# MLP additions behind the first product on VectorE, second preparation piece of a slot behind TensorE's output product, first theta ahead of the last additions

### Which function is being tuned?

```python
x = x + 0.5 * ffn(layernorm(x))          # two _layer calls, weights of layer 0 and 1
x = x + attn(layernorm(x))
x = x + 0.5 * ffn(layernorm(x))          # the same two layers again

def _layer(x, ...):                      # 8 heads of 64, window 64
    h = shift_token(x)                   # second half of the channels comes from the token before
    q, k, v = split(h @ wqkv)
    q, k = rotary_xpos(l2norm(q) * qs, l2norm(k) * ksc)
    x = x + local_attention(q, k, v) @ wo
    h = layernorm(shift_token(x)) * lg + lb
    a, g = split(h @ w1 + b1)            # 341 columns each
    return x + (a * gelu(g)) @ w2 + b2

def attn(x, ...):
    q, k, v = x @ Wq.T + bq, x @ Wk.T + bk, x @ Wv.T + bv
    qk = q @ k.T
    theta = 0.5 + 0.2 * sigmoid(qk) + 0.15 * tanh(qk) + 0.1 * relu(qk)
    return softmax(theta) @ v @ Wo.T + bo
```

### What does the change do?

VectorE's MLP slot takes `residual` of the group two back behind the slot's first `product` in place of ahead of `norms` and that product. TensorE's MLP slot makes `combine` ahead of the second preparation piece of the slot in place of behind it. In VectorE's global slots -1 and 0 the last two `residual` calls stand behind the theta of the slot's query (only slot 0 has one) in place of ahead of it.

```diff
@@ VectorE, mlp_slot
                 if u := group_at(L, g + 1):
                     centre(u)
-                if u := group_at(L, g - 2):
-                    residual(u)
                 if fills(L, g) and (u := tile_at(L + 1, g - NG + 2)):
                     norms(u)
                 product(t, 0)
+                if u := group_at(L, g - 2):
+                    residual(u)
                 product(t, 1)
@@ VectorE
             def global_slot(k):
-                if k <= 0:
-                    residual(group_at(DEPTH - 1, NG - 1 + k))
                 if t := query_at(k - 3):
...
                     nc.vector.tensor_scalar(bias_top[:, q:q + 1], top[:, q:q + 1], -0.1, None,
                                             ALU.mult).then_inc(bias_ready, 1)
+                if k <= 0:
+                    residual(group_at(DEPTH - 1, NG - 1 + k))
                 for n, kind, i in next_pieces(k):
                     prepare(n, kind, i)
@@ TensorE, mlp_slot
                     project_v(u)
+                combine(group_at(L, g - 1))
                 if len(pieces) > 1:
                     prepare(0, *pieces[1])
-                combine(group_at(L, g - 1))
```

### What did one profiled run look like?

The page is one execution under the profiler, slowest core; times in us unless marked ns, Lnnn a source line. Parts: engine busy times, 40 slices in busy tenths (PEclk is TensorE's granted clock), DMA queues, the critical chain, the costliest instruction groups (busy, mean ns, idle before and its releaser), DMA issues.

```text
span 3060.3 us, 84552 instructions
## 1 busy us (share of the span) xinstructions
PE 2986.1 (98%) x30773; PEld 2157.1 (70%) x30773; DVE 2588.4 (85%) x5526; ACT 2093.9 (68%) x5016; POOL 1748.7 (57%) x1158
## 2 busy tenths in 40 slices
PE   7999999999999999989999799999999999999999
PEld 4777777667777777656777577777766677777765
DVE  7999998668888888858999699999866788888866
ACT  4777777436777777328889477777753677777742
POOL 8888886125666665541000688888721566666610
PEclk9999999999999999999999899999999999999999
DMA  5222222102222232100000122222320122222221
GB/s 131 50 50 52 51 57 63 45 18 48 51 49 52 50 64 60 41 1 1 1 1 1 24 52 52 51 51 56 65 52 14 43 50 52 50 52 58 57 49 42
DMA packets 311515, 138.26 MB, mean 45 GB/s; under 512 B 225897, under 2 KB 276546, under 8 KB 311106
## 3 DMA queue, kind: packets, MB, share of 16 engines
q1 hardware_dynamic: 311106, 132.84, 19.9%
HBM read 28.13 MB, written 19.66 MB: 16 GB/s over the span
## 4 chain that ended last, share of the span: by engine, by line
PE 90%; DVE 4%; issue 2%; POOL 2%; ACT 1%; SPq 0%; DMA 0%; DVEq 0%; ACTq 0%; POOLq 0%
PE psum L1264 14%; PE psum L1139 11%; PE psum L1238 8%; PE psum L1285 7%; PE psum L1296 7%; PE psum L1316 7%; PE psum L1194 6%; PE psum L1165 5%; PE psum L1226 5%; PE psum L1330 3%; PE psum L1346 3%; PE psum L1529 3%; PE psum L1505 3%; PE psum L1184 3%; PE psum L1515 2%
## 5 line engine op out<-in xcount | busy, mean ns | idle before, releaser
L491 POOL TENSOR_TENSOR rnorm<-ssq_floor,neg_half 128x16 f32<-128x16 f32 x256 | 750.7, 2932 | 491.0 <-DVE qkr L813 486.2
L566 ACT ACTIVATE shared<-psum,neg_max 128x128 f32<-128x128 f32 x2048 | 596.6, 397 | 39.8 <-DVE neg_max L789 39.8
L496 POOL TENSOR_TENSOR qk_cos<-qk_cos,qk_sin 128x1024 f32<-128x1024 f32 x256 | 607.3, 2372 | 0.0
L1264 PE MATMUL psum<-wqkv,hT 128*128 128x512 f32 x1024 | 532.2, 603 | 17.7 <-DVE qk_sin L775 9.5
L587 ACT COPY shared<-psum 128x512 f32<-128x512 f32 x256 | 150.3, 587 | 435.0 <-PE psum L1226 435.0
L775 DVE TENSOR_TENSOR qk_sin<-psum,sin 128x512 f32<-128x512 f32 x512 | 350.5, 685 | 97.9 <-ACT sq L573 96.6
L780 DVE TENSOR_TENSOR qk_cos<-psum,cos 128x512 f32<-128x512 f32 x512 | 350.6, 685 | 78.6 <-ACT sq L573 78.4
L625 ACT ACTIVATE shared<-psum,b1g 128x512 f32<-128x512 f32 (+1 forms) x192 | 131.7, 686 | 355.2 <-PE psum L1139 352.0
L1139 PE MATMUL psum<-shared,w1g 128*128 128x512 f32 (+1 forms) x768 | 347.2, 595 | 5.4 <-DVE shared L879 4.0
L573 ACT ACTIVATE sq<-psum 128x512 f32<-128x512 f32 x512 | 334.6, 654 | 25.2 <-PE psum L1264 25.2
L1296 PEld LDWEIGHTS psum<-wo,shared 128*128 128x128 f32 x2048 | 267.5, 191 | 115.7 <-issue 115.0
(11 more groups left out here) (132 smaller groups left out, 6382.5 us busy)
## 6 DMA issues: line engine op xcount, KB each, us to landing
vprev<-v SPq DMA_DIRECT2D x512, 130.0 KB, 2.3
token_blocks<-blocks SPq DMA_DIRECT2D x236, 64.0 KB, 1.6
hT<-token_blocks SPq DMA_DIRECT2D x944, 16.0 KB, 1.8
shared<-Y SPq DMA_DIRECT2D x32, 256.0 KB
shared<-Y SPq DMA_DIRECT2D x32, 224.0 KB
out<-X SPq DMA_DIRECT2D x8, 512.0 KB, 3.2
X<-in_L_attn_x SPq DMA_DIRECT2D x7, 512.0 KB, 6.5
wqkv<-in_L_ffn_wqkv SPq DMA_DIRECT2D x4, 512.0 KB, 3.9
```

The costliest lines, as they stand in the source:

```text
L491: nc.gpsimd.tensor_tensor(rnorm[:], ssq_floor[:], neg_half[:], ALU.pow).then_inc(rnorm_ready, 1)
L496: nc.gpsimd.tensor_tensor(both, both, qk_sin[:, t.m % 2, :], ALU.add).then_inc(sum_ready, 1)
L566: last = nc.scalar.activation(probs[:, c * P:(c + 1) * P], bank(3 + i, (c % 4) * P, (c % 4 + 1) * P), ACT.Exp, bias=neg_max[:, c:c + 1])
L1264: nc.tensor.matmul(bank(i), hT[:, t.m * P:(t.m + 1) * P], wqkv[:, i * INNER:(i + 1) * INNER], start=True, stop=True).then_inc(qk_psum, 1)
```

### What were the times without the change?

| what | value |
|---|---|
| median of 3 runs | 3062.69 us (3058.3 to 3063.12) |
| profiled execution | 3062.09 us, span 3060.3 us, granted clock 0.993 |
| TensorE (PE) busy | 2986.1 us, 98% of the span |
| VectorE (DVE) busy | 2588.4 us, 85% |
| ScalarE (ACT) busy | 2093.9 us, 68% |
| GpSimd (POOL) busy | 1748.7 us, 57% |
| chain that ended last | PE 90%, DVE 4%, issue 2%, POOL 2%, ACT 1% |
| one output product (L1165) on TensorE, from 1338.71 | 2.7 us |
| one chunk of the first product (L1139, four matmuls) on TensorE, from 1328.52 | 1.88 us |

### What was predicted before the run?

The prediction took TensorE, busy for 98% of the span, to bound the kernel. It summed 4.0 + 1.6 + 4.8 + 2 = 12.4 us off 3062.7, giving about 3050 us, range 3045 to 3058.

### Did it help?

Run time stayed within half a per cent, down by 0.46%.

| | before | after |
|---|---|---|
| median | 3062.34 us (3058.3 to 3063.12, 5 runs) | 3045.9 us (3045.32 to 3050.89, 5 runs) |
| ratio | | 0.9954, 95% interval 0.9941 to 0.9966 |
| span of the profiled execution | 3060.3 us | 3049.0 us |
| TensorE / VectorE / ScalarE busy | 2986.1 / 2588.4 / 2093.9 us | 2985.1 / 2587.7 / 2094.0 us |

The kernel became faster by 14.1 us by the ratio (0.0046 of 3062.34; 10.4 to 18.1 by its interval) and by 16.4 us by the medians. The busy times of these three engines differ by 1.0 us at most; what went is TensorE's idle time, 74.2 us before (3060.3 - 2986.1) and 63.9 us after, 10.3 of the 11.3 us between the two profiled executions.

What follows compares the result with a forecast made beforehand.

Steps and rivals of the forecast that it cites:

- TensorE bounds the kernel and has no gap in most MLP slots: Most MLP slots: TensorE, busy for 98% of the span, has no gap, so a new VectorE order changes nothing.
- Two chunks wait 4.0 us for VectorE's product: Seam, layer 1's MLP: two gate chunks' waits for the first product, 4.0 us in all, should go.
- 1.6 us of slow clock: Seam chunk behind the product wait: it ran 3.50 us where 1.88 is usual; about 1.6 us may go.
- TensorE's output product, set ahead of the second preparation piece: Seam: a 2.7 us output product between pieces covers the later pieces' waits of 1.8, 1.7 and 1.3 us: 4.8 us.
- These two are worth 10.4 us: Seam: product ahead of the additions (4.0 and 1.6 us) plus output product between pieces (4.8 us).
- VectorE's theta of the first query: Global attention's start: query 2's scores wait 3.1 us for the first theta; 2 us net, as the second theta comes later.
- What is left behind the seam is TensorE work without gaps: Behind the seam: nearly all is TensorE work without gaps, so the 12.4 us saved should reach the end.
- If the slow clock at the seam goes as well, 3045 us: Seam: the faster case, in which the slow clock there goes as well, giving 3045 us.
- The rival of the prediction: Six seam slots: delayed second and third products make next chunks wait, 15 us lost, about 3068 us; slower's chance 0.03.

### Why the prediction held, and which of its steps did not

The main cause: the change ends TensorE's waits at the seam between layer 1's MLP and the global attention, and part of the slow clock behind them; no other stretch gained. There TensorE needs 14.0 us less from the first chunk of the seam's first slot (a chunk is four matmuls of the MLP's first product) to the scores of query 4 (75.8 us for 89.8). The timed gain is 14.1 us by the ratio of the runs, with 10.4 to 18.1 as its interval. With the additions behind the product only in the six slots at the seam, and the two other moves, TensorE took 75.6 us there and the kernel 3047.8 us, against 3045.9 with the move in all 60 slots.

The forecast was 3050 us, 12.4 us less than before, in a range of 3045 to 3058. That 3045.9 lies inside by 0.9 us is in part luck: 14.0 us of the 16.4 between the medians come from the seam, the other 2.4 us from no step of the forecast.

- *TensorE bounds the kernel and has no gap in most MLP slots, so the new order does nothing there.* Right, by that run: it reached the seam after 1305.8 us (1306.3 with the move in all slots), and its last 812.9 us, with the MLP slots of layers 2 and 3, were as long.
- *Two chunks wait 4.0 us for VectorE's product; that ends when the product stands ahead of the additions, and 1.6 us of slow clock with it.* Right: this move alone took 5.7 us off the stretch from the first chunk to the first scores (61.7 us for 67.4) and the kernel to 3055.3 us. Before, the granted clock was 0.50, the lower level (1.2 GHz), from 1333.20 to 1336.50 us, behind the wait of 2.51 us. In that stretch the clock was 0.97 in all three kernels that kept this wait, and 1.00 in the three without it.
- *TensorE's output product, set ahead of the second preparation piece of a slot (first work of the global attention), hides three waits of such pieces, 4.8 us.* Right with the first move, not quite alone: the waits went, but without the first move a new chunk wait of 0.91 us for the product came, and the stretch lost 4.5 us. The moves help each other by 1.0 us (11.3 together, 10.3 as the sum of both alone).
- *These two are worth 10.4 us.* Too small: 11.3 was measured. A wait costs more than the length that the trace gives it. Rows of successive matmuls overlap: chunks whose rows last 1.88 us follow each other at 1.72 us, and each wait loses that 0.16 us, 0.8 us for five waits. The slow clock also ran on into the transposes behind the slow chunk (0.79 us for 0.60), and the first matmul behind each of three other waits took up to 0.1 us longer, 0.3 us in all. So: 8.7 us of waits, 1.8 of slow clock, 0.8 of lost overlap, 0.3 of slower first matmuls, less 0.3 us because two chunks now take 3.88 us where 3.60 us is usual (the second still starts 0.05 us behind the product that it needs), is 11.3.
- *VectorE's theta of the first query (its function of the scores), ahead of the last additions, is worth 2 us net, because the next scores then wait for the second theta.* This is the step whose reason failed, by little in time. The stretch from the first scores to those of query 4 lost 2.7 us. The scores of query 3 did not wait for the second theta with the whole change (it ended at 1375.53 us, they started at 1375.87), and 0.2 us with the first move restricted to six slots. What gave part of the 3.1 us back was another wait: the transposes of query 0's softmax weights waited 2.6 us for ScalarE's first exponentials, 1.4 us before. That leaves 1.8 us net of waits; the other 0.9 us is slow clock, of which the stretch had less after (granted clock 0.91, before 0.85), and which the sum held only for the chunk. ScalarE's timeline of the kernel after shows what the engine did (start, duration, instruction, idle before):

```profile
1368.71 1.11 ACT L720 ACTIVATE shared<-psum,shift 128x1024 f32<-128x1024 f32 x1 [2.14 <-PE psum L1505]
1369.72 1.11 ACT L722 ACTIVATE shared<-psum,shift 128x1024 f32<-128x1024 f32 x1
1370.72 0.58 ACT L690 COPY qk_cos<-psum 128x512 f32<-128x512 f32 x1
1371.33 1.28 ACT L709 ACT_TABLE_LOAD   x1
1372.62 1.15 ACT L709 ACTIVATE shared<-shared,bias_top 128x1024 f32<-128x1024 f32 x1
```

VectorE had the bias of query 0, which the exponentials need, 8.2 us behind the start of the first scores (1370.6 us), where before it took 11.2 us, but ScalarE was still at its work for query 1, then copied a piece and loaded the exponentials' table for 1.28 us. The table load was there before as well (1384.56 us, same length), then behind a bias that came late. The Trainium skill, page "ScalarE: Activation LUTs", section "What ACT_TABLE_LOAD costs", gives about 1283 ns for the load and 1380 ns of draining with it. The trace agrees on the load; a drain doesn't show here, the load starts 0.03 us behind the end of the copy and the exponentials 0.01 us behind the end of the load, so this switch cost 1.3 us.

- *What is left behind the seam is TensorE work without gaps, so the sum reaches the end.* Right for the 288.6 us of the global attention and the last 812.9 us, which are the same within 0.1 us in the kernels before and after and in the four with parts of the change. One stretch in between isn't fixed, the 561 to 566 us from the last query's scores to layer 2's MLP. It has waits of its own, that the change doesn't touch, and a clock that differs between executions. It is why the profiled executions differ by only 11.3 us (3060.3 and 3049.0): its 565.4 us after, against 563.1 before, hid 2.3 us of the 14.0, and the seam was reached 0.4 us later. The medians differ by 16.4 us, but single executions scatter by as much as 6.7 us before (3058.0 to 3064.7) and 5.6 us after (3045.3 to 3050.9). No part of the seam accounts for the 2.4 us between 14.0 and 16.4, and the ratio's interval doesn't ask for it.
- *If the slow clock at the seam goes as well, 3045 us.* The time came near, but not by this: with the first move restricted to six slots the clock stayed at 1.00 from the first chunk to the scores of query 4, and TensorE took 75.6 us there, against 75.8 with part of it at the lower level. Most of what the faster clock saved in the global attention, TensorE then waited for ScalarE's exponentials and the second theta.

The rival of the prediction, that the additions ahead of the second and third products make the next slot's chunks wait, didn't come: of the chunks' waits at the seam 0.05 us is left, and that is for a first product.

### What carries over to other kernels?

On an engine that runs in order, put the operation that the bounding engine waits for ahead of work whose reader comes later, and put a piece of the bounding engine's own work between two links of a chain that it would wait for. Look for the few slots where the bounding engine has gaps; the same reordering in the 54 MLP slots without such gaps was worth nothing. Two such moves can depend on each other, since one brings forward the reader of what the other makes earlier: moving the output product alone made a new wait of 0.91 us, which the product's move removed.

### What did the runs show of the hardware?

The stretch behind the last query's scores ran at a different mean clock in each profile. Six kernels with the same instructions from there to layer 2's MLP were profiled. Three of them gave these 80 us, from 1 us ahead of the last scores (columns: bounds, length, busy us and instructions of TensorE, its weight loads, VectorE, ScalarE and GpSimd, granted clock, DMA share, GB/s; fewer instructions in the same 80 us mean that less of the work was done): of the kernel before, of after, of the kernel with the theta moved alone, in that order.

```profile
1683.30:1763.30 80.00, 60.65 (x468) 41.58 (x468) 55.41 (x118) 39.69 (x90) 53.25 (x47) 0.85 0.13 29
```

```profile
1669.70:1749.70 80.00, 61.09 (x406) 40.96 (x405) 53.47 (x114) 38.27 (x87) 51.02 (x45) 0.81 0.11 24
```

```profile
1680.80:1760.80 80.00, 61.15 (x483) 41.32 (x482) 57.30 (x125) 40.30 (x93) 55.04 (x48) 0.87 0.13 29
```

TensorE waits 12 to 14 times in these 80 us, nearly always for other engines, and its clock is at the lower level (1.2 GHz) for parts of the stretch: in the kernel before the matmuls behind a wait of 4.76 us took 3.78 us (L1529, from 1717.64 us), where the same 16 take 1.95 us elsewhere (from 1393.89 us). The mean clock orders the lengths to layer 2's MLP: 561.2 us at 0.87 (the product's move alone and the theta's move alone), 563.1 at 0.85, 563.7 at 0.83 (with the move in six slots), 565.4 and 565.8 at 0.81 (after, and the output product moved alone). From 0.81 to 0.87 is 0.06 of 80 us, about 4.8 us of work at the upper level (2.4 GHz), and the lengths differ by 4.6 us. So 4.6 us of a time go with the clock of this one stretch, as much as the output product's move brought alone at the seam; no run shows what sets when the clock changes. The Trainium skill, page "TensorE: Matmul & The Clock Gate", section "What's actually happening", says that the clock follows the engine's recent activity and that the count of slow matmuls of one kernel differs between runs. The traces agree: 25 runs of the kernel before had mean granted clocks of 0.991 to 0.994.
